# Second key projections rounded straight from the bank, five split buffers, first loads moved, and three changes beside them

**Profiler page.** The page is one execution under the profiler, slowest core; times in us unless marked ns, Lnnn a source line. Parts: engine busy times, 40 slices in busy tenths (PEclk is TensorE's granted clock), DMA queues, the critical chain, the costliest instruction groups (busy, mean ns, idle before and its releaser), DMA issues. The chain is left out here.

```text
span 1598.4 us, 32831 instructions
## 1 busy us (share of the span) xinstructions
PE 1501.0 (94%) x11680; PEld 659.9 (41%) x11680; DVE 1358.7 (85%) x3310; ACT 1115.5 (70%) x2293; POOL 320.2 (20%) x578
## 2 busy tenths in 40 slices
PE   6589999999999899975999999999999999998998
PEld 3324444444444267742233333333333333333776
DVE  6888888888888278886999999999999999972887
ACT  4517776777767756654288887888788878886665
POOL 6812222222222222144012000000000010002120
PEclk9859999999999999987699999999999999999999
DMA  5531111211111000027541112111111211100000
GB/s 156 144 86 32 44 52 33 59 36 40 55 33 33 2 1 1 1 33 130 87 107 32 32 32 32 32 32 32 31 32 29 34 27 19 23 3 1 15 21 21
DMA packets 102290, 65.76 MB, mean 41 GB/s; under 512 B 63448, under 2 KB 87128, under 8 KB 102128
## 3 DMA queue, kind: packets, MB, share of 16 engines
q1 hardware_dynamic: 102128, 63.67, 18.1%
HBM read 46.06 MB, written 17.56 MB: 40 GB/s over the span
## 5 line engine op out<-in xcount | busy, mean ns | idle before, releaser
L1239 DVE TENSOR_REDUCE ab_maxima<-ab_banks 128x1 f32<-128x512 f32 x1024 | 632.4, 682 | 32.3 <-PE ab_banks L1297 30.2
L1195 ACT ACTIVATE ab_weights<-ab_banks 128x512 f32<-128x512 f32 x1024 | 528.5, 602 | 118.3 <-PE ab_banks L1348 117.9
L1195 ACT ACTIVATE aa_weights<-aa_banks 128x512 f32<-128x512 f32 (+1 forms) x640 | 303.3, 560 | 95.8 <-PE aa_banks L1348 95.4
L1348 PE MATMUL ab_banks<-Q,K 64*128 64x512 bf16 x2048 | 271.9, 378 | 0.0
L1239 DVE TENSOR_REDUCE aa_maxima<-aa_banks 128x1 f32<-128x512 f32 (+2 forms) x384 | 226.3, 639 | 52.8 <-PE aa_banks L1297 51.8
L1297 PE MATMUL ab_banks<-K,Q 64*128 64x512 bf16 x1024 | 252.2, 396 | 18.1 <-DMA K<-k_parts_b 14.4
L1370 PE MATMUL ab_banks<-ab_weights,ab_values 128*9 128x512 f32 x2048 | 267.8, 595 | 0.4 <-ACT ab_weights L1195 0.4
L1297 PEld LDWEIGHTS ab_banks<-K,Q 64*128 64x128 bf16 x1024 | 76.5, 93 | 279.8 <-DVE ab_maxima L1239 236.2
L1297 PE MATMUL aa_banks<-K,Q 64*128 64x512 bf16 (+3 forms) x768 | 181.1, 344 | 9.5 <-DVE aa_maxima L1239 2.2
L1348 PE MATMUL aa_banks<-Q,K 64*128 64x512 bf16 (+3 forms) x1536 | 171.5, 327 | 3.1 <-DMA Q<-max_rows_dram 3.0
L1370 PE MATMUL aa_banks<-aa_weights,aa_values 128*9 128x512 f32 (+3 forms) x1536 | 154.8, 490 | 8.3 <-ACT aa_weights L1195 6.6
(11 more groups left out here) (153 smaller groups left out, 1534.5 us busy)
## 6 DMA issues: line engine op xcount, KB each, us to landing
Q<-q_parts_b SPq DMA_DIRECT2D x288, 32.0 KB
K<-k_parts_b SPq DMA_DIRECT2D x288, 32.0 KB
Q<-q_parts_a SPq DMA_DIRECT2D x64, 96.0 KB
K<-k_parts_a SPq DMA_DIRECT2D x64, 96.0 KB
q_parts_a<-qk_split SPq DMA_DIRECT2D x24, 128.0 KB, 2.4
k_parts_a<-qk_split SPq DMA_DIRECT2D x24, 128.0 KB, 2.4
q_parts_b<-qk_split SPq DMA_DIRECT2D x24, 128.0 KB, 3.4
k_parts_b<-qk_split SPq DMA_DIRECT2D x24, 128.0 KB, 3.5
```

The costliest lines, as they stand in the source:

```text
L1195: act.activation(weights[:, weight_slot(b, r, unit), 0:n], psB[:, at % SCORE_SLOTS, 0:n], ACT.Exp, scale=SCALE).then_inc(b_read, 1)
L1239: dve.tensor_reduce(maxima[:, s].rearrange("p (j t) h -> p j t h", t=KB)[:, j:j + pairs, qt, half:half + 1], bank[:, 0:pairs * n].rearrang ...
L1348: mm = pe.matmul(psB[:, slot, at:at + CHUNK - n0], span(K[q], n, e, x, P * kb, P), span(Q[q], n, e, x, CHUNK * h + n0, CHUNK - n0), start= ...
```

**Timings so far.**

| | before |
|---|---|
| median time | 1602.11 us |
| the profiled execution: its time, its span | 1600.14 us, 1598.4 us |
| PE busy | 1501.0 us, 94% |
| DVE busy | 1358.7 us, 85% |
| ACT busy | 1115.5 us, 70% |
| POOL busy | 320.2 us, 20% |
| mean granted clock of TensorE | 0.961 |

**Computes.**

```python
x = x + attn_a(layernorm(x))   # causal; q and k turned by rope tables over the tokens
x = x + ffn(layernorm(x))      # top 2 of 8 experts, square(relu(x w1)) w2
x = x + attn_b(layernorm(x))   # full attention; biases; one rope angle for all tokens
x = x + ffn(layernorm(x))
# layernorm: (x - mean) / sqrt(var + 1e-5)
# attention: softmax(q k^T / sqrt(8)) v, then a 128 x 128 projection
```

**Modification.**

- Second projections (attention b) only: ACT rounds k with its bias from the PSUM bank into part 1 (`Identity` with a bias), and DVE forms the rest of k in one operation from the bank, the bias and part 1. The f32 copy of k is gone. Parts of k are taken ahead of parts of q.
- Second projections: five split buffers instead of three (two lie in the buffer of the attention weights, which the first exponentials therefore wait for).
- First loads, in six pieces: SP issues three of them (two in the first projections, where the third follows chunk 3's store) after the store of chunk 2, and ACT's queue the other three, one after its work on each of chunks 3, 4 and 5.
- In attention b the second quad is loaded after the row maxima of the first half of the first quad are stored, and the third after those of the second half.
- Both projections: 1/sqrt(var) is a square root on ACT and a reciprocal on DVE, where it was a power on POOL. The experts' stages keep the power.
- End of both attentions: the last half of the output is normalised in two pieces (three quads of heads early, one quad at the end), and the transposes and projections of the two halves interleave.

```diff
         dve.tensor_scalar(std[:, p, :], mv[:, p, :, 1], EPS, None, ALU.add).then_inc(var_ready, 1)
+    def take_root(act, i, k):
+        act.wait_ge(var_ready, i * 2 + (k + 1))
+        act.activation(std[:, k % 2, :], std[:, k % 2, :], ACT.Sqrt).then_inc(std_ready, 1)
+    def invert(dve, i, k):
+        dve.wait_ge(std_ready, i * 2 + (k + 1 - root_from))
+        dve.reciprocal(rstd[:, k % 2, :], std[:, k % 2, :]).then_inc(rstd_ready, 1)
     def centre(pool, i, k):
...
                            mv[:, p, :, 0].unsqueeze(2).broadcast_to([P, CT, C]), ALU.subtract).then_inc(centred, 1)
+    def power(pool, i, k):
+        p = k % 2
         pool.wait_ge(var_ready, i * 2 + (k + 1))
...
     turned = work[:, 10:14, :].rearrange("p (k s) t -> p k s t", s=2)
+    splits = len(stored)
+    def split(k):
+        n = k % splits
+        if n < SPLITS:
+            return parts[:, n]
+        at = 10 + PARTS * (n - SPLITS)
+        return work[:, at:at + PARTS, :].rearrange("p a t -> p (a t)").bitcast(BF16).rearrange("p (s t) -> p s t", s=2)
     psT = banks[:, PSUM_BANKS - 1, :]
     psJ = banks[:, MAX_SLOTS:MAX_SLOTS + NJ, :]
     psV = banks[:, 0:2, :] if rope else banks[:, MAX_SLOTS + NJ:MAX_SLOTS + NJ + 2, :]
-    xn, normed, transposed, passed, take_stats, centre, scale = norm
+    xn, normed, transposed, passed, take_stats, take_root, invert, centre, power, scale = norm
     xT_ready = sem("xT_ready")
...
                     sp.wait_ge(stored[c], STORES + 16)
-            if 2 <= k < 2 + PARTS:
-                early(sp, k - 2)
+                early(sp, PIECES[0:2 if rope else 3])
+            if k == 3 and rope:
+                early(sp, PIECES[2:3])
     def gpsimd(pool):
...
         def third_parts(i, k):
-            for s in range(2):
-                pool.wait_ge(rest1, i * 4 + (2 * k + s + 1))
-                pool.wait_ge(part2, i * 4 + (2 * k + s + 1))
-                pool.tensor_tensor(parts[:, k % SPLITS, s, 2 * CHUNK:3 * CHUNK], rest[:, k % 2, s, :],
-                                   parts[:, k % SPLITS, s, CHUNK:2 * CHUNK], ALU.subtract).then_inc(part3, 1)
+            for n, s in enumerate(order):
+                pool.wait_ge(rest1, i * 4 + (2 * k + n + 1))
+                pool.wait_ge(part2, i * 4 + (2 * k + n + 1))
+                pool.tensor_tensor(split(k)[:, s, 2 * CHUNK:3 * CHUNK], rest[:, k % 2, s, :],
+                                   split(k)[:, s, CHUNK:2 * CHUNK], ALU.subtract).then_inc(part3, 1)
         def steps(i, k):
...
         def second_parts(i, k):
-            for s in range(2):
-                act.wait_ge(rest1, i * 4 + (2 * k + s + 1))
-                act.copy(parts[:, k % SPLITS, s, CHUNK:2 * CHUNK], rest[:, k % 2, s, :]).then_inc(part2, 1)
+            for n, s in enumerate(order):
+                act.wait_ge(rest1, i * 4 + (2 * k + n + 1))
+                act.copy(split(k)[:, s, CHUNK:2 * CHUNK], rest[:, k % 2, s, :]).then_inc(part2, 1)
         for k in first_chunks:
             if k == 1:
                 copy_xT(0, 0)
+            take_root(act, 0, k)
             scale(act, 0, k, True)
         def steps(i, k):
             p = k % 2
+            if follows(i, k, 2):
+                take_root(act, i, k + 2)
             if k > 0:
...
                          psV[:, p, :].rearrange("p (a d) -> p a d", d=D)).then_inc(v_stored, 1)
-            act.wait_ge(stored[k % SPLITS], k // SPLITS * STORES + 16)
-            for s in range(2):
-                act.wait_ge(full_ready, i * 4 + (2 * k + s + 1 + FULL_FROM))
-                act.copy(parts[:, k % SPLITS, s, 0:CHUNK], full[:, p, s, :]).then_inc(part1, 1)
+            act.wait_ge(stored[k % splits], k // splits * STORES + 16)
+            for s in range(FULLS):
+                act.wait_ge(full_ready, i * 4 + (FULLS * k + s + 1 + FULL_FROM))
+                act.copy(split(k)[:, s, 0:CHUNK], full[:, p, s, :]).then_inc(part1, 1)
+            if not rope:
+                act.wait_ge(projected, NJ * k + 2)
+                act.activation(split(k)[:, 1, 0:CHUNK], psJ[:, 1, :], ACT.Identity, bias=W["bk"]
+                               ).then_inc(part1, 1)
+            if 3 <= k < 3 + PARTS:
+                for c in range(2):
+                    act.wait_ge(stored[c], STORES + 16)
+                early(act, PIECES[k:k + 1])
         chunks(act, steps, 2)
         second_parts(0, CHUNKS - 1)
     def rests(dve, i, k):
         p = k % 2
-        for s in range(2):
+        for s in range(FULLS):
             dve.wait_ge(part1, i * 4 + (2 * k + s + 1))
-            dve.tensor_tensor(rest[:, p, s, :], full[:, p, s, :], parts[:, k % SPLITS, s, 0:CHUNK],
+            dve.tensor_tensor(rest[:, p, s, :], full[:, p, s, :], split(k)[:, s, 0:CHUNK],
                               ALU.subtract).then_inc(rest1, 1)
...
                 rests(dve, i, k - 1)
-            for s in range(2):
-                dve.wait_ge(part3, i * 4 + (2 * k + s + 1))
+            if follows(i, k, 2):
+                invert(dve, i, k + 2)
+            for s in range(FULLS):
+                dve.wait_ge(part3, i * 4 + (2 * k + order[s] + 1))
                 if rope:
...
                     dve.wait_ge(projected, i * (2 * NJ) + (NJ * k + s + 1))
-                    if s == 0:
-                        dve.tensor_scalar(full[:, p, s, :], psJ[:, s, :], W["gain"], W["gain_bq"],
-                                          ALU.mult, ALU.add).then_inc(full_ready, 1)
-                    else:
-                        dve.tensor_scalar(full[:, p, s, :], psJ[:, s, :], W["bk"], None,
-                                          ALU.add).then_inc(full_ready, 1)
+                    dve.tensor_scalar(full[:, p, s, :], psJ[:, s, :], W["gain"], W["gain_bq"],
+                                      ALU.mult, ALU.add).then_inc(full_ready, 1)
             if not rope:
                 dve.wait_ge(v_ready, i * 2 + (k + 1 + 2))
                 dve.tensor_tensor(V[:, bass.ds(i * 128 + k * 64, 64), 0:D],
                                   psV[:, p, :].rearrange("p (a d) -> p a d", d=D),
                                   W["bv"].rearrange("p (a d) -> p a d", d=D), ALU.add).then_inc(v_stored, 1)
+                dve.wait_ge(part1, 2 * k + 2)
+                dve.scalar_tensor_tensor(rest[:, p, 1, :], psJ[:, 1, :], W["bk"], split(k)[:, 1, 0:CHUNK],
+                                         ALU.add, ALU.subtract).then_inc(rest1, 1)
         chunks(dve, steps, 2)
...
                     pe.wait_ge(taken, i * (2 * NJ) + (NJ * k + w + 1))
-                else:
-                    pe.wait_ge(full_ready, i * 4 + (2 * k + w + 1))
+                elif w == 0:
+                    pe.wait_ge(full_ready, k + 1)
+                elif k:
+                    pe.wait_ge(rest1, 2 * k - 1)
                 pe.matmul(psJ[:, w, :], W[side], xT[:, p, :], start=True, stop=True).then_inc(projected, 1)
...
         if last and g == half + 4:
-            steps.append(("normalise", 0))
+            steps.append(("normalise", 0, 0, QUADS, 0))
+            if ending:
+                steps.append(("normalise", 1, 0, QUADS - 1, 1))
         if project and g == 4:
-            steps.append(("normalise", 1))
+            steps.append(("normalise", 1, 0, QUADS, 1))
         if project and g in (6, 7):
-            steps.append(("turn_batch", g - 6))
+            steps.append(("turn_batch", g - 6, g - 6))
         if project and g in (8, 9):
...
         round_plans = {r: quad_steps(causal, True, r == QUADS, 2, r == QUADS - 1) for r in range(1, QUADS + 1)}
-        last_plans = {r: quad_steps(causal, True, False, min(2, QUADS - 1 - r), r == QUADS - 1) for r in range(1, QUADS)}
-        last_plans[QUADS] = [("weigh", G - LATE + n, 1) for n in range(LATE)] + [
-                             ("turn_out", 1, 1), ("normalise", 1),
-                             ("turn_batch", 0), ("turn_batch", 1), ("project", 0), ("project", 1)]
+        last_plans = {r: quad_steps(causal, True, False, min(2, QUADS - 1 - r), r == QUADS - 1, r == QUADS - 1)
+                      for r in range(1, QUADS)}
+        last_plans[QUADS] = [("weigh", G - 2, 1), ("turn_batch", 0, 0), ("weigh", G - 1, 1), ("turn_out", 1, 1),
+                             ("normalise", 1, QUADS - 1, QUADS, 2), ("project", 0),
+                             ("turn_batch", 1, 2), ("project", 1)]
         PER_ROUND = sum(uses(x) for x in round_plans.values())
...
             projection.late_stores(sp)
-            load(0, 1)
+            if causal:
+                load(0, 1)
             def turn_x():
...
                                          ).then_inc(rows_loaded[h], 16)
-                        if (by, h) == (0, 0 if rnd is first else 1) and exists(rnd, r, 2):
+                        if rnd is first and not causal and by == 0:
+                            load(0, 1 + h)
+                        elif (by, h) == (0, 0 if rnd is first else 1) and exists(rnd, r, 2):
                             load(*batch_quad(b, r + 2))
```

(78 more changed lines are left out.)

**Forecast.** The prediction took three changed stretches to lie on the path that sets the end: first projections 5, second projections 5 and ends of the attentions 2.5 us, summing to 12.5 us faster, so 1589.5 us, range 1582 to 1598.

**Effect.** Change in run time: +0.26%.

The changed kernel takes 1606.49 us (median of 17 runs, 1603.38 to 1610.24) against 1602.22 us for the kernel before (17 runs, 1597.93 to 1605.5). The ratio is 1.0026, with a 95% interval of 1.0018 to 1.0034: about 4 us slower.

The account below looks back on a forecast made before the run.

Parts of the forecast that it names:

- Second projections: Before attention b: transfers end last; without their waits the first score matmul starts 6 us sooner, net gain 5 us.
- the price of the moved loads in attention b: Attention b: the second quad's loads come later, after the first row maxima; 1 us taken back.
- First projections: Power leaves POOL, full at 7.6 us a chunk; DVE limits at 6.6 us; 0.8 us for six chunks, about 5 us.
- ring: Second projections: DVE waits for ACT's rounding of k, ACT for DVE's statistics; some 6.7 us a chunk, 5.55 before.
- Rounding k from its bank: Second projections: makes DVE wait for ACT in each chunk; projections end near 745 us, 2 us later than before.
- Ends of the attentions: Last normalisation falls from 1.07 us to about a third, and the chain shortens: 1.3 us each, 2.5 us in all.
- The forecast of the slower side: Attention b: 18 loads from ACT stretch the ring, late second-quad loads stall PE and DVE; 15 us or more, about 1606 us.

**Why the prediction was wrong.**

The prediction was 12.5 us faster (1589.5 us); the kernel became 4.3 us slower (1606.49). The main cause of the measured outcome is the order of SP's queue in the first round of attention b. Attention goes by quads of four heads, and PE can compute the scores that ACT exponentiates only when SP has stored that quad's row maxima to DRAM and read them back. The change moves the 36 loads of the third quad from behind the row maxima of the first quad's first half to behind those of its second half. There they stand ahead of the round trip of x through DRAM (SP sends x, waits 8.7 us until it has landed, and reads it back in another order), and both stand ahead of the store of the second quad's row maxima. The loads take 13.1 us to issue, and the queue had had some 3 us to spare there. So that store went out at 828.21 us, 10.2 us after ACT had the rows ready. It was issued right behind the reads of x, and the reads of the rows followed 5.8 us after it, where they follow after 1.4 us in the kernel with the round trip moved: 4.4 us more. PE waited 10.3 us and then worked at the lower clock until about 841 us.

Three runs show it. With the third quad's loads issued right behind the second quad's, the kernel took 1597.05 us, 9.4 us less. With the loads left where the change put them and only the round trip of x moved behind that row store (and its bias added a quad later), it took 1593.8 us, 12.7 us less. The kernel before, with only the loads of the second and third quads moved, took 1613.9 us against 1603.06, 10.8 us more. The interval of that last difference is 7 to 16 us, so it agrees with the 12.7.

- **The step that failed: the price of the moved loads in attention b.** The prediction said that the second quad's loads come later and took 1 us back for that. It looked for a wait on the loaded data. In the changed kernel there was none: PE never waited for the second quad's K or Q. In the kernel before with these loads alone moved PE did wait 1.6 us for that K, which is of the size that was taken back. The price was 12.7 us, and it came from the third quad's loads, which the prediction did not follow. It had asked when the moved transfers land, and not what is issued behind them in the same queue.
- **First projections: right mechanism, wrong size.** The prediction took the power off POOL's full chunk and gained 0.8 us for each of six chunks, about 5 us. POOL did come free. But DVE, the next limit, needed 7.14 us and not 6.6. The 0.5 us lie in the small addition of epsilon: it took 1.18 us, where in the kernel before it took 0.53 us in the chunks of 7.58 us (and once, in an earlier chunk, also 1.18). The two subtractions behind it took 2.24 us, as they did before (2.25); with POOL idle they take 1.29 us. In the next chunk the two took 0.17 and 3.22 us, nearly the same sum. These are DVE operations beside a busy POOL. The Trainium skill, "SBUF — State Buffer", section "SBUF: two separate sides", says that VectorE and GpSimd share a pair of ports as an exclusive lock, which a DVE operation with two SBUF inputs takes against a GpSimd operation that reads SBUF. The subtractions, with two SBUF inputs, agree with it (2.24 us against 1.29); why the addition takes longer no run here isolates. A chunk gained 0.44 us. And six chunks were too many: before, four of them stood POOL's 7.6 us apart, and the last two 5.89 us in both kernels. In addition ACT stood for 3.25 us around the issue of its first two loads, at 48.20 and 49.54 us, and that chunk took 8.07 us (52.67 - 44.60), which took the gain of one chunk back. The tiles of x land at other times in each execution, so the whole is counted from the second chunk's statistics: from there to the experts' first transpose the kernels with the changed projections and ends took 551.8 to 554.8 us in four traces, and those with the old ones 555.2 and 555.4, so about 2 us are gained, 1 us of them by the end of the attention. The gain in the projections is about 1 us instead of 5; between POOL's first and last adds of the two profiled executions it is 0.4 us.
- **Second projections: ring and start nearly right.** Forecast was that ACT and DVE, waiting for each other in every chunk (a ring), would need 6.7 us for a chunk where it was 5.55, and that the first score matmul would come 6 us sooner all the same; it is 7.16 us, and the matmul comes 54.3 us after the stage's first statistics instead of 58.7: 4.4 us. The two waits for transfers (of ACT for a split buffer, 4.37 us, and of PE for the first quad's K, 14.40 us) are gone, as forecast. Not in the sum was that the square root makes ACT load a table four times where the kernel before did it once (1.28 us each). The last of the loads stands before the first exponentials of attention b, when their scores are ready:

```profile
782.34 1.28 ACT L1257 ACT_TABLE_LOAD   x1 [9.73 <-PE ab_banks L1411]
783.63 4.03 ACT L1257 ACTIVATE ab_weights<-ab_banks 128x512 f32<-128x512 f32 x8
```

  The first scores were computed 2.7 us sooner than before (780.95 against 783.63 us), and the exponentials began only 1.1 us sooner (783.63 against 784.74). The Trainium skill, "ScalarE: Activation LUTs", section "What ACT_TABLE_LOAD costs", gives 1283 ns for the load, and the trace agrees with 1.28 us. The page adds a drain, for 2.66 us in all, and the trace does not agree with that: the exponential starts within 0.02 us of the load's end, and at the load before it a copy ends at 697.02 us, the load starts at 697.04 and the square root at 698.33, 1.31 us in all.
- **Rounding k from its bank.** The prediction counted it as a longer chunk that the earlier loads would outweigh, and they did. But it had no reason to be kept: with k taken as before (f32 copy, then rounded), in a kernel that had the third quad loaded right behind the second, the time fell from 1597.05 to 1590.34 us, a chunk from 7.16 to 5.61 us, and the first score matmul came 5.9 us sooner, 48.4 us after the stage's first statistics. The kernel before has it at 58.7 us. So the five buffers, the loads issued sooner and the square roots together brought it 10.3 us forward, and rounding k from its bank took more than half of that back. No run separates those three.
- **Ends of the attentions: right, a little large.** Forecast 1.3 us each; measured 0.97 and 0.99 us.
- **The forecast of the slower side.** It said that the loads issued by ACT would stretch the ring and that the second quad's late loads would stall PE, for 1606 us. That this is the measured time is chance. The ring took 7.16 us in the chunks with ACT's loads as in those without, and the second quad's loads stalled nothing in the changed kernel.

Without the stall the rest of the change is worth 8 to 9 us (1593.8 us against 1602.22 and 1603.06), where the prediction had 13.5 before it took 1 us back. So even without the stall the change gains 4 to 5 us less than that, about 4 us of them in the first projections.

**What to carry to other kernels.**

When a transfer is moved in a queue, list what is issued behind it up to the next command that an engine waits for, with its issue time. Here 36 loads, one every 0.34 us, took 12 to 13 us to issue, and a 12 KB store that PE needed could not leave before them, however late the loads themselves were wanted. A wait inside that queue adds to it: by an estimate from the changed kernel's trace, without the 8.7 us for x to land the queue would have come free at 819.5 us instead of 828.17, 1.5 us after the rows and not 10.2.

And removing work from an engine can lengthen a chunk if it makes two engines wait for each other in it: DVE had less to do, and the chunk went from 5.55 to 7.16 us. With the work given back it took 5.61.

**What the runs showed of the hardware.**

- A stall of PE costs clock as well. In the changed kernel PE stood from 825.4 to 835.75 us; the granted clock was 0.50 from 828 to 840 us and 1.00 from 842. In the kernel before with the loads alone moved PE stood until 840.4 us, and the clock was 0.50 from 834 to 846. So PE worked 5 to 6 us at the lower level after each stall. It fits with 12.06 us lost around a wait of 10.3.
- A 12 KB store can be slow behind large transfers. From the row store's issue to that of the reads that wait for it there are 1.4 us in the kernel with the round trip of x moved. Where the store was issued right behind the 2 MB that come back for x, it was 5.8 us in the changed kernel, and 5.7 to 6.6 us in three other kernels; in the kernel before, where it was issued 3.3 us after them, it was 2.6 us.
- In the second projections ACT goes on computing while its queue issues loads of 0.3 us, and the chunk stays at 7.16 us. In the first projections its first load issue took 1.31 us, and ACT stood for 3.25 us: 1.5 us before that issue and 1.7 us during it and the next. What it stood for ahead of the issue, the trace does not name.
